# First graph layer: addition fused on VectorE, head products moved behind it, stages handed to the next tick, weight loads reordered

## The edit

On VectorE the end of a group's first-layer work (`finish`) now also scales the attended rows and adds them to x, reading them from PSUM, with one fused operation per graph; ScalarE's scaling and GpSimd's addition are gone, and with them the buffer between them. The two small products that the first layer needs (`r_w0`, `b0rep` with `r_a`) are made first; the key, query and output-bias products are made at the end of the first layer (`key_products`), the head products behind them at the start of pass B (`head_products`), and the heads are split in the first gated step. VectorE's and GpSimd's stages change order, and statistics and x loads run one group further ahead, so that each step of the normalization is handed over to the next tick. Of the loads, the first weights and the step matrices now come ahead of x, `fc_w` behind it, and `fp_w` once the first step product is made.

```diff
--- before.py
+++ after.py
...
@@ -259,6 +262,10 @@
         hd_s, HTd_s = work[6], work[5]
         adjTd_s = sT[:, 0:2 * ROWS].rearrange("p (b j e) -> p b j e", b=2, j=GW)
 
+        def product_bank(l):
+
+            return (2, 3, 4, 6, 7)[l]
+
         def sm(h, k):
 
             return small[:, h % 2, 4 * ((h // 2) % 2) + k]
@@ -279,12 +286,12 @@
 
         @block.sync
         def _(sp):
+            for dst, src in W_FIRST:
+                sp.dma_start(dst, src).then_inc(w_first, 16)
+            sp.dma_start(*W_GRU[0]).then_inc(w_gru, 16)
             for g in range(2):
                 sp.dma_start(x_all[:, g], x_dram[:, g]).then_inc(x_ld[g], 16)
-            for dst, src in W_FIRST:
-                sp.dma_start(dst, src).then_inc(w_first, 16)
-            for dst, src in W_GRU:
-                sp.dma_start(dst, src).then_inc(w_gru, 16)
+            sp.dma_start(*W_GRU[1]).then_inc(w_fc, 16)
 
             def load_x(g, b, _):
                 if isinstance(g, int) and g < 2:
@@ -297,7 +304,7 @@
                 back(sp, a_Ta, g - 3)
                 sp.dma_start(adj4[:, q], adj_dram[:, g]).then_inc(a_ld[q], 16)
 
-            sweep((1, [(4, by_pairs(load_x)), (2, load_adj)]), ring=4)
+            sweep((1, [(5, by_pairs(load_x)), (2, load_adj)]), ring=4)
 
             sp.wait_ge(c_glo, NG * (STEPS - 1) + 10)
 
@@ -374,17 +381,12 @@
                                               ALU.mult, ALU.add)
                 last.then_inc(ln_h, 1)
 
-            def add_attended(g, b, _):
-
-                pool.wait_ge(a_at, g + 1)
-                pool.tensor_tensor(x_all[:, g], x_all[:, g], at_s[:, b], ALU.add).then_inc(a_x1, 1)
-
             def deg_pow(g, b, _):
 
                 pool.wait_ge(a_s3, g * 2 + 1)
                 pool.tensor_tensor(deg[:, g], deg[:, g], half[:, :], ALU.pow).then_inc(d_pow, 1)
 
-            sweep((1, [(4, ln_pow(A_PH)), (3, normalize_x), (-3, add_attended)]), (1, [(4, ln_pow(B_PH))]))
+            sweep((1, [(3, normalize_x), (4, ln_pow(A_PH))]), (1, [(4, ln_pow(B_PH))]))
 
             def deg_pow_in_second_step(g, b, l):
                 if l == 1:
@@ -519,14 +521,22 @@
                         dve.tensor_copy(sT[:, 512 * k:512 * k + n], ps[:, k, 0:n]).then_inc(p_Tc, 1)
                 dve.wait_ge(p_Tc, TB // 2)
                 dve.wait_ge(p_TcA, TB // 2)
-                dve.tensor_copy(b0rep, r_b0.to_broadcast([P, P]))
+                dve.tensor_copy(b0rep, r_b0.to_broadcast([P, P])).then_inc(p_rep, 1)
+                dve.tensor_copy(W0e[:, 0:P], sT[:, 0:P])
+                for b in range(2):
+                    last = dve.memset(Y_s[b][:, :, P + 1:P + 2], 1.0)
+                last.then_inc(a_ycol, 1)
+                dve.wait_ge(p_w0, 1)
+                dve.tensor_copy(W0e[:, P:P + 2], ps[:, 5, 0:2])
+                dve.tensor_copy(c0[:, :], ps[:, 5, 2:4]).then_inc(p_w0c, 1)
+                dve.wait_ge(p_w0c, 1)
+                dve.tensor_tensor(c0[:, 0:1], c0[:, 0:1], ab[:, :], ALU.add).then_inc(p_w0e, 1)
                 dve.tensor_copy(fcbrep, along(r_fcb))
                 for k in range(2):
                     dve.tensor_copy(fcbkq[:, k * LOW:k * LOW + HEADS], r_fcb)
                 dve.tensor_copy(gate_b[:, 2:3], r_bih[:, 2:3])
                 dve.tensor_copy(gate_b[:, 3:4], r_bhh[:, 2:3])
                 dve.tensor_tensor(gate_b[:, 0:2], r_bih[:, 0:2], r_bhh[:, 0:2], ALU.add).then_inc(p_bld, 1)
-                dve.tensor_copy(W0e[:, 0:P], sT[:, 0:P])
                 dve.tensor_copy(W2T[:, :], sT[:, P:2 * P])
                 whhT = sT[:, T_WHH * P:(T_WHH + 3) * P]
                 dve.tensor_copy(gru_w[:, 0, STEPS], whhT).then_inc(p_hi, 1)
@@ -538,26 +548,27 @@
                     return
                 for l in range(STEPS):
                     dve.wait_ge(p_ahi, l + 1)
-                    dve.tensor_tensor(gru_w[:, 1, l], ps[:, l, 0:3 * P], gru_w[:, 0, l].bitcast(F32), ALU.subtract)
+                    dve.tensor_tensor(gru_w[:, 1, l], ps[:, product_bank(l), 0:3 * P], gru_w[:, 0, l].bitcast(F32),
+                                      ALU.subtract).then_inc(p_lo, 1)
+
+            def keep_keys(g):
+
+                dve.wait_ge(p_mm, STEPS + 1)
+                wqk = ps[:, 2, 8:8 + 2 * HEADS].rearrange("p (h t) -> p t h", t=2)
+                for k in range(2):
+                    dve.tensor_copy(Wkq[:, k * LOW:k * LOW + HEADS], wqk[:, 1 - k])
+                for rows, col, bias in ((slice(0, HEADS), 32, r_kb), (slice(LOW, KQ), 33, r_qb)):
+                    dve.tensor_tensor(ckq[rows], ps[rows, 2, col:col + 1], bias[rows], ALU.add)
+                dve.tensor_tensor(ce[:, :], ps[:, 2, 128:256], ce[:, :], ALU.add).then_inc(p_done, 1)
+
+            def split_heads(g, b, l):
+                if l > 0 or g != 1:
+                    return
                 for k in range(2):
                     dve.wait_ge(p_ahi, STEPS + k + 1)
                     s = slice(512 * k, 512 * k + 512)
-                    dve.tensor_tensor(G[:, 1, s], ps[:, 6 + k], G[:, 0, s].bitcast(F32), ALU.subtract)
-                dve.wait_ge(p_mm, STEPS + 3)
-                dve.wait_ge(w_small, 16 * len(W_SMALL))
-                dve.tensor_copy(W0e[:, P:P + 2], ps[:, 5, 0:2])
-                dve.tensor_copy(c0[:, :], ps[:, 5, 2:4]).then_inc(p_hi, 1)
-                dve.wait_ge(p_hi, 2)
-                dve.tensor_tensor(c0[:, 0:1], c0[:, 0:1], ab[:, :], ALU.add)
-                wqk = ps[:, 5, 8:8 + 2 * HEADS].rearrange("p (h t) -> p t h", t=2)
-                for k in range(2):
-                    dve.tensor_copy(Wkq[:, k * LOW:k * LOW + HEADS], wqk[:, 1 - k])
-                for rows, col, bias in ((slice(0, HEADS), 32, r_kb), (slice(LOW, KQ), 33, r_qb)):
-                    dve.tensor_tensor(ckq[rows], ps[rows, 5, col:col + 1], bias[rows], ALU.add)
-                last = dve.tensor_tensor(ce[:, :], ps[:, 5, 128:256], ce[:, :], ALU.add)
-                last.then_inc(p_done, 1)
+                    dve.tensor_tensor(G[:, 1, s], ps[:, 6 + k], G[:, 0, s].bitcast(F32), ALU.subtract).then_inc(p_lo, 1)
                 dve.wait_ge(p_done, 1)
-
                 dve.tensor_copy(Wkq2[:, 0], Wkq[:, :])
                 dve.tensor_copy(ce_rows[:, :], ce[:, :]).then_inc(p_ce, 1)
                 dve.wait_ge(p_ce, 1)
@@ -569,11 +580,6 @@
                 dve.scalar_tensor_tensor(ce_rows[:, :], ce[:, :], ident[:, 1:2], ce_rows[:, :].bitcast(F32),
                                          ALU.mult, ALU.add).then_inc(p_ce, 1)
 
-                for b in range(2):
-                    last = dve.memset(Y_s[b][:, :, P + 1:P + 2], 1.0)
-                last.then_inc(a_ycol, 1)
-
-
             def take_edges(g, q, _):
 
                 dve.wait_ge(a_ld[q], (g - q) * 4 + 16)
@@ -584,7 +590,6 @@
                 dve.wait_ge(a_agg, g + 1)
                 agg = ps[:, 4:6, :].rearrange("p k (j e) -> p k j e", e=256)
                 den = small[:, b, 2].rearrange("p (k j) -> p k j", j=2)
-                back(dve, a_at, g - 1)
                 dve.tensor_tensor(den, agg[:, :, :, P], ef[:, g].rearrange("p (k j) -> p k j", j=2), ALU.mult).then_inc(a_s1, 1)
                 dve.tensor_scalar(deg[:, g].rearrange("p (k j) -> p k j", j=2), agg[:, :, :, P + 1], 1.0, None,
                                   ALU.add).then_inc(a_s3, 1)
@@ -592,16 +597,24 @@
                 dve.reciprocal(small[:, b, 3], small[:, b, 2]).then_inc(a_s2, 1)
                 dve.wait_ge(a_s2, g + 1)
                 dve.tensor_tensor(small[:, b, 4], small[:, b, 3], ef[:, g], ALU.mult).then_inc(a_s3, 1)
+                dve.wait_ge(a_s3, 2 * g + 2)
+                for j in range(GW):
+                    o = (j % 2) * 256
+                    last = dve.scalar_tensor_tensor(x_all[:, g, j], ps[:, 4 + j // 2, o:o + P], small[:, b, 4, j:j + 1],
+                                                    x_all[:, g, j], ALU.mult, ALU.add)
+                last.then_inc(a_x1, 1)
 
             def keep_gT(g, q, _):
 
+                if g == 3:
+                    dve.wait_ge(p_mm, STEPS + 3)
                 dve.wait_ge(b_g, g + 1)
                 dve.tensor_copy(gT_all[:, g], ps[:, 1]).then_inc(b_gT, 1)
 
-            sweep((1, [(2, prepare), (4, by_pairs(ln_stats(A_PH, lambda g, b: dve.wait_ge(x_ld[b], (g - b) * 8 + 16)))),
-                            (-2, by_pairs(finish)), (3, by_pairs(ln_shift(A_PH))), (0, take_edges), (2, prepare_more)]),
+            sweep((1, [(2, prepare), (-2, by_pairs(finish)), (3, by_pairs(ln_shift(A_PH))),
+                       (5, by_pairs(ln_stats(A_PH, lambda g, b: dve.wait_ge(x_ld[b], (g - b) * 8 + 16)))), (0, take_edges), (2, prepare_more)]),
                   (1, [(4, by_pairs(ln_stats(B_PH, lambda g, b: dve.wait_ge(a_x1, g + 1)))),
-                       (3, by_pairs(ln_shift(B_PH))), (1, keep_gT)]), ring=4)
+                       (3, by_pairs(ln_shift(B_PH))), (1, keep_gT), (-1, by_pairs(once(keep_keys)))]), ring=4)
 
 
             def split_h(g, b, l):
@@ -716,7 +729,7 @@
```

(101 more changed lines are left out.)

## The program it belongs to

```python
h = relu(layernorm(x))                       # layer 1: attention over the graph
h = einsum('bnd,ed->bne', h, W_w) + W_b
e, f = h @ a_w[:128], h @ a_w[128:]
u = adj * exp(e[:, :, None] + f[:, None, :] + a_b[0])
x = x + einsum('bnm,bmd->bnd', u / sum(u, axis=2), h)

h = relu(layernorm(x))                       # layer 2: five gated (GRU) steps
for l in range(5):
    m = h @ weight[l]
    agg = einsum('bij,bid->bjd', (adj != 0), m)
    h = gru_cell(agg, h, w_ih, w_hh, b_ih, b_hh)
x = x + h

x = x + relu(D^-1/2 (adj + I) D^-1/2 relu(layernorm(x)) @ W + b)   # layer 3

h = relu(layernorm(x))                       # layer 4: 8 heads
fp = (h @ fc_w + fc_b) split in 8 heads; q = fp @ q_w + q_b; k = fp @ k_w + k_b
x = x + sigmoid(concat(softmax(masked(q + k^T)) @ fp) @ fp_w + fp_b + h)
```

## Where the time went without the edit

| | |
|---|---|
| median of 3 runs | 953.41 us (950.43 to 956.95) |
| profiled execution, its own time | 953.6 us |
| its span in the trace | 951.8 us |
| busy: TensorE, VectorE, ScalarE, GpSimd | 93%, 78%, 81%, 72% |
| mean granted TensorE clock | 0.983 |

### Its profile

How to read it: one execution, slowest core, us unless ns; L and a number is a source line. 1 busy time by engine, 2 the same in 40 slices (tenths; PEclk the granted TensorE clock), 3 DMA queues, 4 the chain that set the end, 5 groups by cost and what they waited for, 6 DMA issues and landing times.

```text
span 951.8 us, 18681 instructions
## 1 busy us (share of the span) xinstructions
PE 885.4 (93%) x5465; PEld 770.3 (81%) x5465; DVE 741.0 (78%) x2642; ACT 771.6 (81%) x1581; POOL 681.2 (72%) x624
## 2 busy tenths in 40 slices
PE   4887789999999999999999976879999999999997
PEld 3877668888888888888888866758888888888886
DVE  4676766666666666666669999988999999999885
ACT  1499987777777777777776657989999999999996
POOL 3599435656777656556557756679999999899896
PEclk9799999999999999999999988999999999999999
DMA  7241000000000000000000012110100111100100
GB/s 212 67 134 35 0 2 1 1 1 1 1 1 1 1 1 1 1 1 1 1 1 1 23 39 73 48 37 19 46 27 27 27 38 37 28 27 27 34 20 23
DMA packets 48138, 25.36 MB, mean 27 GB/s; under 512 B 2851, under 2 KB 47606, under 8 KB 48038
## 3 DMA queue, kind: packets, MB, share of 16 engines
q1 hardware_dynamic: 46768, 23.44, 8.7%
q10 hardware_dynamic: 1078, 0.53, 0.2%
q0 software_dynamic: 192, 0.20, 0.1%
HBM read 18.92 MB, written 4.19 MB: 24 GB/s over the span
## 4 chain that ended last, share of the span: by engine, by line
PE 45%; POOL 30%; issue 11%; DVE 8%; ACT 4%; DMA 1%; SPq 0%; DVEq 0%; POOLq 0%; ACTq 0%
POOL edges L430 12%; PE ps L1134 11%; PE ps L1136 11%; PE ps L1135 11%; PE ps L1187 6%; POOL gT_all L423 6%; POOL edges L423 6%; PE ps L1166 4%; POOL work L373 3%; DVE bn L460 2%; POOL rstd L365 2%; ACT work L803 1%; DMA hT_all<-in_L_gnn_fc_w 1%; DVE mv L466 1%; ACT hT_all L939 1%
## 5 line engine op out<-in xcount | busy, mean ns | idle before, releaser
L398 POOL TENSOR_TENSOR work<-hT_all,work 128x512 f32<-128x512 f32 x80 | 120.6, 1507 | 158.6 <-ACT work L904 158.6
L1134 PE MATMUL ps<-split,gru_w 128*128 128x512 f32 x480 | 195.0, 406 | 1.4 <-DVE split L612 1.4
L1136 PE MATMUL ps<-split,gru_w 128*128 128x512 f32 x480 | 188.0, 392 | 0.0
L1135 PE MATMUL ps<-split,gru_w 128*128 128x512 f32 x480 | 187.2, 390 | 0.0
L430 POOL TENSOR_TENSOR edges<-edges,small 128x512 f32<-128x512 f32 x128 | 139.2, 1088 | 0.0
L1279 PE MATMUL ps<-hT_all,edges 128*128 128x128 f32 x1024 | 135.5, 275 | 0.0
L402 POOL TENSOR_TENSOR work<-work 128x512 f32<-128x512 f32 x80 | 129.5, 1619 | 6.3
L1279 PEld LDWEIGHTS ps<-hT_all,edges 128*128 128x128 f32 x1024 | 125.6, 192 | 0.8
L635 DVE SCALAR_TENSOR_TENSOR work<-ps,gate_b,work 128x512 f32<-128x512 f32 x80 | 60.1, 751 | 73.0 <-ACT work L896 72.8
L612 DVE TENSOR_TENSOR split<-hT_all,split 128x512 fp32r<-128x512 f32 x80 | 72.6, 908 | 51.1 <-ACT split L879 51.1
L1136 PEld LDWEIGHTS ps<-split,gru_w 128*128 128x128 f32 x480 | 90.1, 188 | 20.4
(11 more groups left out here) (178 smaller groups left out, 2315.1 us busy)
## 6 DMA issues: line engine op xcount, KB each, us to landing
gT_all<-in_adj SPq DMA_DIRECT2D x32, 256.0 KB, 2.9
x_all<-in_x SPq DMA_DIRECT2D x16, 256.0 KB, 3.3
work<-in_adj SPq DMA_DIRECT2D x16, 256.0 KB, 2.8
out_x<-x_all SPq DMA_DIRECT2D x16, 256.0 KB, 2.3
gru_w<-split SPq DMA_DIRECT2D x64, 4.0 KB
gru_w<-gru_w SPq DMA_DIRECT2D x64, 4.0 KB
hT_all<-in_L_gnn_fp_w ACTq DMA_DIRECT2D x1, 512.0 KB, 8.8
hT_all<-in_L_gnn_fc_w SPq DMA_DIRECT2D x1, 512.0 KB, 9.9
```

The lines of the kernel that those rows point to most:

```text
L398: pool.tensor_tensor(flat(diff[:, b]), hT_all[:, g], flat(cand_n[:, b]), ALU.subtract).then_inc(c_d, 1)
L1134: pe.matmul(ps[:, bank], hi, split[:, b, src], start=start, stop=False)
L1135: pe.matmul(ps[:, bank], lo, split[:, b, src], start=False, stop=False)
L1136: return pe.matmul(ps[:, bank], hi, split[:, b, src + 1], start=False, stop=stop)
```

## Measured

New time over old: 0.9971, so close to no change.

The changed kernel took 950.35 us (median; 947.34 to 952.93) beside 953.0 us for the kernel before in the same comparison. The ratio is 0.9971, with a 95% interval of 0.996 to 0.9982: about 2.7 us faster, not 12. The time lies just outside the predicted range (934 to 949), on its upper side. The profiled execution spans 948.1 us, against 951.8.

The account below looks back on a forecast made before the run. The prediction took the change to act on the first 100 of 951.8 us, with TensorE the limit after that. Its terms, -9 - 3 - 3 + 3 = -12, gave 941 us, range 934 to 949.

Parts of the forecast that it names:

- earlier start: Ahead of the first layer: with head and key products moved behind it, the pipeline starts 8 to 10 us earlier, counted -9.
- shorter ticks, up to the gated layer: First graph layer: 11 steady ticks gain 0.3 us each, 3 us, and the last four ticks another 3 us.
- moved products and their splits: At the boundary of the two passes and the recurrent layer's start: some 5 us of TensorE work plus splits, charged 3.
- later layers: After the first 100 of 951.8 us: TensorE is the limit and the change hardly touches it.
- the steady tick: First layer: GpSimd's about 4.0 us sets the tick; without the addition VectorE limits at 3.65, 11 ticks gaining 3 us.
- the last ticks: Last four first-layer ticks: full ScalarE sheds 1.2 us a tick, VectorE lets 0.8 come through, gaining 3 us.
- The load order: At the start: the new order of loads may give 0 to 2 us, none of it counted.
- strongest way to the slower side: First layer: small product stalls behind GpSimd's power, ticks 4.4 us; moved products cost 6, start gives only 5: 959 us.

## Looking back

### Why the prediction was wrong

**The outcome in one sum.** The change starts the first layer's aggregations 8.0 us earlier (42.27 to 34.26) and then hands most of it back: from the first aggregation to the gated layer it takes 95.24 us instead of 93.48, and the first gated step 87.28 instead of 85.47. With 0.1 lost on the way to the last layer and 0.7 in it, the spans differ by 3.7 us, and the medians by 2.7. The main cause of the small gain is that the weight products moved out of the start still stand on the path in their new place: with them put back ahead of the layer, and everything else of the change kept, the kernel took 953.67 us; that costs 9.3 us at the start and saves 4.8 up to the gated layer and 1.8 in its first step. So of the 9.3 us that the move gains, 6.6 come back.

Against the prediction's terms, by the traces:

| term | predicted | measured |
|---|---|---|
| earlier start | -9 | -8.0 |
| shorter ticks, up to the gated layer | -6 | -3.1 |
| moved products and their splits | +3 | +6.6 |
| later layers | 0 | +0.8 |
| sum | -12 | -3.7 |

The measured ticks are those of the kernel with the products put back ahead (first aggregation to gated layer 90.42 us, before 93.48).

**What carries the gain.** With the fused addition alone, added to the kernel before, the kernel took 951.13 us, ratio 0.9976; the whole change has 0.9971. The rest of the change, a start 7.7 us earlier against that kernel (34.26 and 41.92) with all that it hands back, is worth 0.8 us in the medians, which is not clear of the noise.

**Right: the start.** The prediction said that the first layer would start 8 to 10 us earlier, because GpSimd stood idle for 9.92 us ahead of it until the products and VectorE's evictions behind them were through. The first aggregation came 8.0 us earlier. One step of it came out later than said: the splits of the step products, expected to be through at about 25 us as before, end at 28.5 in the changed kernel, where the copies that the products need start 4.2 us later than before (18.59 against 14.43). Not counted by the prediction: TensorE's granted clock was 0.50 (the lower level, 1.2 GHz) in 29.2 to 39.4 us before, and is 1.00 in 20.9 to 34.3 us of the changed kernel. With the products put back ahead it is 0.50 again, in 33.1 to 39.9 us, so a part of their 9.3 us may be the clock; how much stays open.

**Right: the steady tick.** It said that GpSimd, at about 4.0 us a tick (its three terms add up to 4.10, a little over the tick of 3.96), was the limit, and that without the addition on it VectorE would set the tick, at 3.65 us, as four fused additions cost it 1.0 and the small product of two 128x4 tensors falls by 0.7. The tick went from 3.96 to 3.58; the four additions take 1.13, the small product fell from 883 to 178 ns.

**Right in size but not carried through: the last ticks.** It gave 3 us to the steady ticks and 3 to the last ones, where ScalarE was full. With the products out of the way, first to last aggregation takes 54.64 us instead of 60.25: 5.6 saved, near the 6 it said. But the next stage, pass B (the normalization of the new x and the first aggregation of the gated layer), takes 35.78 instead of 33.23, so only 3.1 of the 5.6 reach the gated layer. The step that failed is the end of this term, where the gain was taken as kept: the fused additions of the last two groups are made by the engine that has pass B's statistics and copies in the same queue. VectorE is busy 7.14 of 7.90 us there, where before it was 4.49 of 6.20. With the fused addition alone, added to the kernel before, the same stage takes 36.23 us and TensorE waits there 1.00 and 1.62 us for VectorE's copies; the gated layer starts 2.7 us earlier. Where the clock falls blurs the border between the two stages, not their sum: TensorE's clock was 0.50 for 3.4 us before the last aggregation in the kernel before (94.0 to 97.4 us), and behind it in these two (104.8 to 108.2 and 104.5 to 107.9).

**Wrong: the term that comes back.** This is the larger miss. The prediction put the moved products at some 5 us of TensorE work and charged 3 for them and their splits. They are 6.9 us of work, 4.93 for the keys and the output bias and 1.95 for the heads, and with the splits they cost 6.6: 4.8 between the first aggregation and the gated layer, 1.8 in the first gated step. Of the 6.9 us, 4.8 stood on TensorE's path, and the splits on the other engines came on top. Three parts:

- The key and output-bias products take TensorE 4.93 us, between the last two aggregations, which come 7.8 us apart instead of 3.0. TensorE's queue is in order, so pass B and the last group both wait behind them. With this block thinned to about 1.1 us the kernel took 947.05 us, and first aggregation to gated layer shrank by 3.9. A part of that is the clock, which is 0.51 for 3.4 us behind the full block and 1.00 behind the thinned one.
- The rest of the 4.8, about 0.9 by difference, falls to the head products and the 1.1 us left of the block; no run has the head products alone.
- The splits of the heads, the keys and the output bias run on ScalarE and VectorE in the second tick of the gated layer. Timeline of the changed kernel there:

```profile
139.40 1.29 DVE L570 TENSOR_TENSOR G<-ps,G 128x512 fp32r<-128x512 f32 x2 [0.65 <-ACT G L839]
...
141.30 0.21 DVE L573 CAST ce_rows<-ce 128x128 fp32r<-128x128 f32 x1
...
142.40 0.35 DVE L580 SCALAR_TENSOR_TENSOR ce_rows<-ce,ident,ce_rows 128x128 fp32r<-128x128 f32 x1
...
142.67 0.69 DVE L625 TENSOR_TENSOR split<-hT_all,split 128x512 fp32r<-128x512 f32 x1
...
144.77 0.72 ACT L916 ACTIVATE work<-work,gate_b 128x512 f32<-128x512 f32 x1 [2.82 <-DVE work L652]
...
145.39 0.66 PE L1196 MATMUL ps<-ident,hT_all 128*128 128x128 f32 x4 [1.54 <-DVE hT_all L639]
```

The splits stand ahead of the next tick's VectorE work; ScalarE then idles 2.82 us and TensorE, which sets the time of this layer, 1.54. VectorE's free share of that layer's ticks was no protection: its work is a chain that TensorE waits for, and the extra came in one lump. With the products and splits back ahead of the first layer, the third and the fourth group's first gated products are 5.4 us apart again instead of 7.2. The prediction's premise that behind the first layer TensorE is the limit and hardly touched failed here.

**The load order.** The prediction gave it 0 to 2 us and counted none. It costs at the start: with only the x loads put ahead of the weights again, the first aggregation came 1.3 us earlier. That kernel took 949.3 us, against 950.35, with overlapping intervals. The weights land early enough either way; what TensorE waits for, about 4 us in both, is VectorE's copy of them, and VectorE stands before that at the statistics, waiting for x.

**Open.** The last layer took 0.7 us longer in the changed kernel's trace than before. The traces of the fused addition alone and of the products ahead have 0.4 longer, so the moved products are not needed for it; that of the thinned block has 1.1. With the x loads first it took 2.7 longer, 2.1 of it in its first 25 us, where that trace's granted clock was 0.86, against 0.93 before. What sets these differences is not shown.

### What to carry to other kernels

Here 6.6 of the 9.3 us gained by moving work off the start came back. Such work is free only on an engine that waits at that moment, and in pieces smaller than the wait; an in-order queue makes the whole block a delay for everything behind it, on the engine that sets the pace and on the engines that feed it. Price a moved block at its full time, and take off only what a named idle stretch can hold. When an engine is relieved, follow the gain past the end of the stage: the last groups' work on the newly loaded engine meets the first work of the next stage.

### What the runs showed of the hardware

**An addition on GpSimd held up a tiny operation on VectorE, a power did not.** VectorE's product of two 128x4 tensors in SBUF took 883 ns on average of nine in the kernel before (44 to 76 us). Seven of them stood beside GpSimd's 128x512 addition (1271 ns), took 1.01 to 1.17 us and ended with it (kernel before, timeline, 62.4 to 64 us):

```profile
62.53 1.27 POOL L380 TENSOR_TENSOR x_all<-x_all,work 128x512 f32<-128x512 f32 x1
...
62.80 1.02 DVE L594 TENSOR_TENSOR small<-small,gT_all 128x4 f32<-128x4 f32 x1
```

Without the addition the average was 178. In the changed kernel it starts inside GpSimd's power (timeline, 60 to 72 us):

```profile
62.02 1.00 POOL L372 TENSOR_TENSOR rstd<-ve,half 128x4 f32<-128x4 f32 x1
...
62.12 0.16 DVE L599 TENSOR_TENSOR small<-small,gT_all 128x4 f32<-128x4 f32 x1
```

and is not slowed, though the power reads SBUF too. So it went in 8 of the 9 in 44 to 76 us (161 to 165 ns); the ninth started 0.28 us before the end of a GpSimd normalization and took 295 ns. The Trainium skill, in "SBUF — State Buffer", section "Summary: rules for kernel authors", states that where a VectorE operation has two SBUF inputs and GpSimd's reads SBUF, the second one to issue blocks until the first finishes. The row of before agrees for the addition (1.02 us, to its end), and the ninth for the normalization; the rows just shown do not for the power, which lasts 1.00 us over 4 columns and lets the product through in 0.16. The measurement decides: the prediction's strongest way to the slower side, which was built on such a stall behind the power, did not happen.

**The granted clock fell in the moved block.** Windows of the changed kernel:

```profile
86.90:91.00 4.10, 4.10 (x40) 4.07 (x39) 3.64 (x20) 2.39 (x7) 1.01 (x1) 0.99 0.02 6
91.00:94.40 3.40, 3.40 (x18) 3.40 (x18) 0.32 (x4) 0.60 (x1) 1.01 (x1) 0.51 0.01 2
94.40:98.00 3.60, 3.60 (x34) 3.60 (x34) 2.84 (x12) 2.13 (x5) 0.00 (x0) 1.00 0.00 0
```

For 3.4 us the clock is 0.51, the lower of its two levels (1.2 of 2.4 GHz), though TensorE is busy throughout by the records; ahead of it stood the products of two and of one columns and the first of the output bias. Four transposes took 1.06 us there instead of 0.60. With the block thinned, the clock is 1.00 in all of 30 to 130 us. That the block brings the lower clock is not shown: the kernel before, without a block there, has such a stretch too, with TensorE busy throughout:

```profile
94.00:97.40 3.40, 3.40 (x18) 3.40 (x17) 2.09 (x14) 3.40 (x12) 0.67 (x1) 0.50 0.03 5
```
